# A routed 1x1 convolution on 8 cores: w1 transposed on the host, its scale applied in the activation, the late weights loaded later

## What was changed

w1 arrives from the host as (128 input channels, 2 halves, 128 outputs) and is loaded straight into the tile that the convolution reads; the tokens' activation applies the scale as well as the shift, and the first one waits for both. The fold of w1, its two transposes and the copy from PSUM are gone. The load of the late weights is issued behind the square root. The batch norm's scratch space moves to another PSUM bank, and there are ten warm-up matmuls where there were eleven.

```diff
-WARM_UP = 11
+WARM_UP = 10
...
-        ps_bn = ps_mix[:, 0:2 * NBN].rearrange("p (r b) -> p r b", r=2)
+        ps_bn = ps_logits[:, 0:2 * NBN].rearrange("p (r b) -> p r b", r=2)
...
         @block.scalar
         def _(act):
-            act.dma_start(w1_raw[:, :, :].rearrange("p k c -> p (k c)"), w1).then_inc(w1_in, 16)
-            act.dma_start(late_raw[:, :, :], w_late).then_inc(late_in, 16)
+            act.dma_start(w1T[:, :, :], w1).then_inc(w1_in, 16)
 
             act.wait_ge(bn_step, 1)
             nc.scalar.activation(bn_root[:, :], ps_bn[:, 0], ACT.Sqrt).then_inc(root_made, 1)
+            act.dma_start(late_raw[:, :, :], w_late).then_inc(late_in, 16)
...
             def token_silu(n):
                 act.wait_ge(conv_done, n + 1)
-                nc.scalar.activation(token_bank(n)[:, :], token_bank(n)[:, :], ACT.Silu, bias=shift[:, 0:1])\
+                if n == 0:
+                    act.wait_ge(bn_step, BN_STEPS)
+                nc.scalar.activation(token_bank(n)[:, :], token_bank(n)[:, :], ACT.Silu, bias=shift[:, 0:1],
+                                     scale=bn_scale[:, 0:1])\
                     .then_inc(tok_silu, 1)
...
-            dve.wait_ge(w1_in, 16)
-            nc.vector.tensor_scalar(w_scaled[:, 0:KC], w1_raw[:, :, :], bn_scale[:, 0:1], None, ALU.mult)\
-                .then_inc(w1_folded, 1)
...
-            dve.wait_ge(w1_turned, KC)
-            turned = ps_y[:, 0, 0:KC * P].rearrange("p (k c) -> p k c", k=KC)
-            nc.vector.tensor_copy(w1T[:, :, :], turned).then_inc(w1_ready, 1)
...
-            pe.wait_ge(consts_made, 4)
-            pe.wait_ge(w1_folded, 1)
-            for k in range(KC):
-                nc.tensor.transpose(ps_y[:, 0, k * P:(k + 1) * P], w_scaled[:, k], ident[:, :]).then_inc(w1_turned, 1)
...
             def conv(n):
                 if n == 0:
-                    pe.wait_ge(w1_ready, 1)
+                    pe.wait_ge(w1_in, 16)
```

More of the change, by code:

```diff
@@ L135, in moe_conv_kernel @@
         mix = sb("mix", [P, 2, CHUNK])
-        w1_raw = sb("w1_raw", [P, KC, P])
         late_raw = sb("late_raw", [P, E + CO, P])
-        w_scaled = sb("w_scaled", [P, KC + E + CO, P])
+        w_scaled = sb("w_scaled", [P, E + CO, P])
         w1T = sb("w1T", [P, KC, P])
@@ L201, in moe_conv_kernel @@
         root_made = sem("root_made")
-        w1_folded = sem("w1_folded")
-        w1_turned = sem("w1_turned")
-        w1_ready = sem("w1_ready")
         router_high = sem("router_high")
@@ L439, in _ @@
             pool.wait_ge(bn_step, SCALE_STEP)
-            nc.gpsimd.tensor_tensor(w_scaled[:, KC:], late_raw[:, :, :],
+            nc.gpsimd.tensor_tensor(w_scaled[:, :, :], late_raw[:, :, :],
                                     bn_scale[:, 1:NBN].unsqueeze(2).broadcast_to([P, E + CO, P]), ALU.mult)\
@@ L539, in _ @@
             assert bn_done == SCALE_STEP
-            dve.wait_ge(w1_in, 16)
-            nc.vector.tensor_scalar(w_scaled[:, 0:KC], w1_raw[:, :, :], bn_scale[:, 0:1], None, ALU.mult)\
-                .then_inc(w1_folded, 1)
             link(nc.vector.tensor_tensor(ps_bn[:, 0], bn_m, bn_scale[:, :], ALU.mult))
             link(nc.vector.tensor_tensor(shift[:, :], bn_b, ps_bn[:, 0], ALU.subtract))
-            dve.wait_ge(w1_turned, KC)
-            turned = ps_y[:, 0, 0:KC * P].rearrange("p (k c) -> p k c", k=KC)
-            nc.vector.tensor_copy(w1T[:, :, :], turned).then_inc(w1_ready, 1)
+            assert bn_done == BN_STEPS
             def low_late(g):
@@ L662, in _ @@
                 nc.tensor.matmul(ps_y[:, E - 1], tok_hi[:, 0, 0:P], tok_hi[:, 0], start=True, stop=True)
-            pe.wait_ge(consts_made, 4)
-            pe.wait_ge(w1_folded, 1)
-            for k in range(KC):
-                nc.tensor.transpose(ps_y[:, 0, k * P:(k + 1) * P], w_scaled[:, k], ident[:, :]).then_inc(w1_turned, 1)
             def turn_late(g):
-                pe.wait_ge(late_folded, 1)
+                if g == 0:
+                    pe.wait_ge(consts_made, 4)
+                    pe.wait_ge(late_folded, 1)
                 for i in range(GROUP):
-                    nc.tensor.transpose(ps_y[:, 1 + g, i * P:(i + 1) * P], w_scaled[:, KC + g * GROUP + i], ident[:, :])\
+                    nc.tensor.transpose(ps_y[:, 1 + g, i * P:(i + 1) * P], w_scaled[:, g * GROUP + i], ident[:, :])\
                         .then_inc(late_turned, 1)
@@ L758 @@
 SCALE_STEP = 7
+BN_STEPS = 9
 def build_program(x_shape, params_shape, w1_shape, late_shape, out_shape):
@@ L793 @@
     w_late = np.ascontiguousarray(np.concatenate([center, w3.reshape(-1, P, w3.shape[1]).transpose(1, 0, 2)], axis=1))
-    w1 = np.ascontiguousarray(L0_conv_w1)
+    w1 = np.asarray(L0_conv_w1)
+    w1 = np.ascontiguousarray(w1.reshape(w1.shape[0], -1, P).transpose(2, 1, 0))
     in_maps = [{"x": np.ascontiguousarray(x[c * images:(c + 1) * images]), "params": params, "w1": w1, "w_late": w_late}
```

## The computation

```
tokens = silu(bn1(einsum('bchw,oc->bohw', x, w1)))        # x: 32 x 256 x 80 x 80, w1: 128 x 256
logits = tokens @ router_w.T + router_b                    # 4 experts
wd     = the two largest softmax weights of each token, renormalised, else 0
ye     = silu(ebn(einsum('nc,eoc->neo', tokens, ew[:, :, :, 1, 1])))
out    = silu(bn3(einsum('bchw,oc->bohw', sum_e wd * ye, w3))) + x
```

## Where the time went without the edit

| | |
|---|---|
| time, median of 3 runs | 399.34 us (382.53 to 402.04) |
| the profiled execution | 378.74 us, span of its slowest core 377.2 us |
| busy share of the span | PE 92%, DVE 84%, POOL 81%, ACT 70% |
| the chain that ended last | PE 75%, issue 7%, POOL 6%, DVE 3%, DMA 3%, ACT 3% |
| granted TensorE clock, 9.0 to 16.7 us | 0.78 (1.00 from 0 to 9 and from 16.7 to 200 us) |
| DMA share, 0 to 9 / 9 to 16.7 / 60 to 200 us | 0.72 / 0.98 / 0.99 |
| parameters on chip, first VectorE step | 3.81 us |
| `shift` written | 7.93 us |
| first token activation | 14.04 us, behind a table load of 1.28 us |

### Profiler output for the unedited kernel

One profiled execution on the slowest core, in us unless ns is written; L12 is line 12 of the kernel. 1 busy time (PEld: TensorE's weight loads), 2 busy tenths in 40 slices (PEclk: granted clock), 3 DMA queues, 4 the chain that ended last, 5 costly groups with the idle time before them and its releaser, 6 DMA issues.

```text
span 377.2 us, 6060 instructions; the slowest of 8 cores (369.4 to 377.2 us)
## 1 busy us (share of the span) xinstructions
PE 348.4 (92%) x1231; PEld 218.8 (58%) x1231; DVE 317.6 (84%) x546; ACT 263.8 (70%) x431; POOL 307.0 (81%) x360
## 2 busy tenths in 40 slices
PE   5998999899999999999999999999999898877683
PEld 4455656556666566665656666566665566454450
DVE  3258989999889889888988988998898998889674
ACT  1465778677878778787887878778787686756551
POOL 3732979788988898898899889888998788999761
PEclk9899999999999999999999999999999999999986
DMA  7980459979999999999999999999999667868865
GB/s 187 314 280 10 118 108 203 266 132 280 249 218 247 268 219 223 271 249 209 260 261 227 226 272 223 211 279 259 190 263 237 175 100 188 194 132 186 211 165 193
DMA packets 56243, 80.17 MB, mean 213 GB/s; under 512 B 17040, under 2 KB 19216, under 8 KB 56208
## 3 DMA queue, kind: packets, MB, share of 16 engines
q1 hardware_dynamic: 42864, 54.10, 48.0%
q0 software_dynamic: 13056, 25.17, 38.1%
q10 hardware_dynamic: 288, 0.52, 0.5%
HBM read 26.76 MB, written 26.21 MB: 140 GB/s over the span
## 4 chain that ended last, share of the span: by engine, by line
PE 75%; issue 7%; POOL 6%; DVE 3%; DMA 3%; ACT 3%; SPq 1%; POOLq 1%; DVEq 0%; ACTq 0%
PE ps_tok L693 20%; PE ps_y L678 10%; PE ps_y L679 10%; PE ps_y L681 9%; PE ps_mix L737 9%; PE ps_out L737 9%; POOL acc L418 3%; PE ps_logits L709 3%; PE ps_logits L711 3%; DMA gates<-weight_T 3%; SPq L318 1%; POOL out_ring L434 1%; DVE acc L615 1%; PE ps_mix L693 1%; PE ps_out L693 1%
## 5 line engine op out<-in xcount | busy, mean ns | idle before, releaser
L489 ACT ACTIVATE ps_y<-ps_y,shift 128x512 f32<-128x512 f32 x200 | 132.1, 662 | 20.0 <-PE ps_y L681 16.2
L418 POOL TENSOR_TENSOR acc<-acc 128x1024 f32<-128x1024 f32 x50 | 141.3, 2825 | 5.0 <-DVE acc L615 5.0
L634 DVE STREAM_SHUFFLE gates<-gates 128x1024 f32<-128x1024 f32 x100 | 134.5, 1405 | 0.0
L615 DVE TENSOR_TENSOR acc<-ps_y,gates 128x1024 f32<-128x1024 f32 x100 | 119.1, 1230 | 1.6 <-ACT ps_y L489 1.1
L678 PE MATMUL ps_y<-tok_hi,wT_hi 128*128 128x512 f32 x200 | 96.6, 483 | 11.6 <-DVE acc L615 11.5
L693 PE MATMUL ps_tok<-x_ring,w1T 128*128 128x512 f32 x176 | 84.6, 604 | 5.4 <-DVE tok_lo L609 4.6
L679 PE MATMUL ps_y<-tok_hi,wT_lo 128*128 128x512 f32 x200 | 79.2, 396 | 0.0
L681 PE MATMUL ps_y<-tok_lo,wT_hi 128*128 128x512 f32 x200 | 78.8, 394 | 0.0
L434 POOL DMA_DIRECT2D out_ring<-x_ring x48 | 57.8, 1204 | 19.4 <-DVE acc L615 11.6
L427 POOL TENSOR_TENSOR mix<-acc 128x512 f32<-128x512 f32 x50 | 63.9, 1278 | 5.8 <-POOL acc L418 5.6
L474 ACT ACTIVATE ps_tok<-ps_tok,shift 128x512 f32<-128x512 f32 x44 | 29.1, 662 | 50.0 <-PE ps_tok L693 50.0
(11 more groups left out here) (74 smaller groups left out, 298.4 us busy)
## 6 DMA issues: line engine op xcount, KB each, us to landing
x_ring<-x SPq DMA_DIRECT2D x48, 512.0 KB, 5.8
out_ring<-x_ring POOLq DMA_DIRECT2D x48, 512.0 KB, 6.3
out<-out_ring SPq DMA_DIRECT2D x46, 512.0 KB, 5.7
out<-out_ring SPq DMA_DIRECT2D x8, 256.0 KB, 2.9
gates<-weight_T SPq DMA_DIRECT2D x100, 16.0 KB, 4.4
x_ring<-x SPq DMA_DIRECT2D x4, 256.0 KB, 7.8
late_raw<-w_late ACTq DMA_DIRECT2D x1, 384.0 KB, 6.6
w_raw<-w ACTq DMA_DIRECT2D x1, 128.0 KB, 2.8
```

Of the source, the lines that this page charges most:

```text
L418: nc.gpsimd.tensor_tensor(acc[:, n % 2, 0:2], acc[:, n % 2, 0:2], acc[:, n % 2, 2:4], ALU.add)\
L489: silu = nc.scalar.activation(ps_y[:, e], ps_y[:, e], ACT.Silu, bias=shift[:, 1 + e:2 + e])
L615: return nc.vector.tensor_tensor(where.rearrange("p e (h c) -> p e h c", h=2), ps_y[:, e:e + 2].rearrange("p e (h c) -> p e h c", h=2), ga ...
L634: nc.vector.stream_shuffle(rows, rows, [0] * BLOCK).then_inc(rows_spread[h], 1)
```

## Timing with the edit

The edit cost 0.66% of the run time.

The changed kernel took 379.91 us (median of 20 runs, 379.14 to 383.07); the kernel before, timed beside it, 397.55 us (20 runs, 377.04 to 424.76). What remains gives a ratio of 1.0066 (95% interval 1.0048 to 1.0084): the changed kernel is 0.66%, about 2.5 us, slower.

What follows compares the result with a forecast made beforehand. The prediction took the late weights' load, then GpSimd's fold and clearing, to hold the first logits and TensorE: the start's 3 to 5 us gain given back, about 2 us added to 399.3, so 401 us expected, range 378 to 405.

Steps and rivals of the forecast that it cites:

- Convolution 0 follows the warm-up at about 5.9 us: Kernel start, TensorE: without w1's chain the first convolution follows ten warm-up matmuls, some 3 us sooner than 9.09 us.
- The late weights land at 11 to 12.5 us: Late weights' load, issued behind the square root from about 5.9 us: lands near 11 to 12.5 us.
- The first partial sum of logits comes 0.7 to 2.2 us later: GpSimd, after folding and clearing: free for the first logits only at 19.4 to 20.9 us, against a start at 18.75.
- TensorE stops ahead of the fourth chunk's router, and the clock costs another 1 to 2 us: Fourth chunk's router: TensorE waits for VectorE's low tokens, resumes 0.7 to 2.2 us later; idle clock may add 1 to 2.
- The sum is +2 us: Whole kernel: the start's gain is given back and about 2 us are added to 399.3 us.
- The rival in which the scale slows the activation: Tokens' activation, follow-up's rival: scale makes it 0.75 against 0.66 us, 50 times, some 4 us in all; no chance given.

## Afterwards

### Why the prediction was right in its sign and its total, and where it missed

The forecast was about 2 us slower, within 2%; measured were 2.5 us, 0.66% slower (ratio 1.0066, interval 1.0048 to 1.0084). The level of 401 us was missed, at 379.91 us: it stood on 399.34 us, the median of three runs of before that lay between 382.53 and 402.04, and the range of 378 to 405 us was as wide as that. **The main cause is the later issue of the late weights' load.** GpSimd folds these weights and then clears the gates' buffer for 6.93 us before it takes the first logits, from which the experts' gates are made. The load took 10.1 us from its issue at 4.74 us, so that the clearing ended at 22.6 us instead of 17.2 (medians of the cores), and VectorE's first product with the gates came at 40.9 us instead of 36.1. With the load alone put back into its old place, the rest of the change kept, the kernel took 376.59 us instead of 379.91 and a core's span fell from 377.1 to 370.7 us. With the load left late and the gates cleared ahead of it, the span fell as far, to 370.7 us: the clearing is what the load delays.

- *Convolution 0 follows the warm-up at about 5.9 us.* It started at 7.7 us (median). Ahead of it stood the first chunk of x, which the prediction had not priced. With the late load back in front, the convolution started at 9.3 us, as before, and waited 3.32 us for x on the slowest core. With the load late and w1 still folded and turned on the chip, it also started at 9.3 us, and waited for w1's copy. So taking w1's fold, transposes and copy off the path gained nothing by itself, and taking the late load's 384 KB out of the way of x gained nothing by itself either: the 1.6 us needed both.
- *The late weights land at 11 to 12.5 us.* They landed at 14.84 us on the slowest core, although the load was issued at 4.74 us and not at the 5.9 us assumed: the issue did not wait for the square root, which started at 5.97 us. The step that failed is the time to landing: the prediction kept it near the 6.6 us of an issue at 1.51 us, when one x load had been issued ahead of it; from 4.74 us, with six ahead, it was 10.1 us, between that and the 13.5 us that the x loads of this stretch took (median). That a load from another queue shares the 16 DMA engines with the x loads fits the Trainium skill (DMA: Bandwidth & Descriptors, Queues, rings and completion order): each DMA engine takes packets from its queues in turn. The traces agree in kind, on both sides: late weights slower behind x (10.1 us instead of 6.6), and x later beside the late weights (with w1 from the host, the convolution that waits for x starts at 9.3 us instead of 7.7).
- *The first partial sum of logits comes 0.7 to 2.2 us later.* It came 3.1 us later in the median and 4.6 on the slowest core, for the same reason.
- *TensorE stops ahead of the fourth chunk's router, and the clock costs another 1 to 2 us.* This held. On the slowest core TensorE was busy for 2.96 of 9.3 us, then ran at a granted clock of 0.50 from 26 to 31 us. The two convolutions behind the stop took 3.41 and 2.30 us on the chain of waits, where later ones take 1.72: some 2.3 us for the clock. One core that kept its clock had its first product at 38.6 us, the slowest at 42.2. With w1 still turned on the chip, the load moved and VectorE's flip (below) put one place earlier, TensorE stopped for less, busy for 6.3 us of that stretch in the median of the cores instead of 4.0, and the first product came at 39.5 us rather than 40.9: the earlier convolutions deepened the stop.
- *The sum is +2 us.* Its own terms, 0.7 to 2.2 us and 1 to 2 us, make 1.7 to 4.2. The start alone lost 4.8 us at the first product with the gates. What brought part of it back was not foreseen: in the kernel before, VectorE's flip of the fifth pair, an operation on the ranks of the logits that takes 0.14 us elsewhere, stood as busy for 3.5 us on every core, near 63 us, and ended as GpSimd's sum did. In the changed kernel it happened to start 0.11 us ahead of GpSimd's DMA issue (slowest core) and was short. Put one place forward in the kernel before, and nothing else, the flip was short there too, and a core's span fell from 374.2 to 370.3 us. That is the level of the changed kernel with its load early (370.7 us), which leaves nothing for w1's part.

What the short flip was worth in the changed kernel is less than those 3.9 us. At the product of the last chunk, the load moved on the kernel before costs 3.2 us (358.2 to 361.4), the flip put forward as well gives back 2.2 (359.2), and w1 from the host costs 1.2 (360.4, the changed kernel): 2.2 us in all. These are single executions, and the last step is no larger than what executions of one kernel differ by. With the load alone moved, where the flip stayed long on each of the four cores looked at, one run took 380.27 us, no less than the changed kernel's 379.91.

So the size of the total is luck in part: the start's delay was sized too small by 2.8 us, and some 2 us came back by a wait of before that the profile's rows showed and that was not looked for. The rival in which the scale slows the activation was real in its row (0.75 instead of 0.66 us) and cost nothing that can be seen: with it, and the load early, a core's span was 370.7 us, against 370.3 without.

The other 0.7 us of a core's span lie behind the last chunk's product. The rest of the program took 16.6 us from there on the slowest core of the changed kernel, at a granted clock of 0.59 from 372 us on, and 14.4 us on core 3, whose clock stayed at 1.00 up to 372 us. Why the lower clock falls so differently there was not tried.

### What to carry to other kernels

Before a chain is shortened, look for what else its consumer waits for: the first convolution had x as its second wait, landing at nearly the same time. A load that is moved later is to be costed by the queues it then meets, and by all that stands behind it in its consumer's fixed order, here a clearing of 6.9 us that needed none of it. A start that moves by some microseconds also re-deals near-ties between engines later on, and a row whose longest instance is 25 times its median (0.14 and 3.51 us) shows where.

### What the runs showed of the hardware

- A small VectorE operation can show as busy for as long as GpSimd works: the flip for 3.51 us through GpSimd's DMA issue and sum, and casts of 16 elements for 5.67 us through GpSimd's clearing, each ending within 0.1 us of GpSimd's operation. A tensor_scalar that writes PSUM took 0.17 us in the middle of the same clearing (at 4.03 us). The Trainium skill (SBUF — State Buffer, Who interferes with whom) says that VectorE's copies, casts and tensor_scalar can, when their operands allow it, take a second pair of ports that GpSimd uses too, and that whoever comes first holds it for the whole instruction. The runs agree in part: the long operations are a tensor_scalar and two casts. But a start behind GpSimd's issue does not settle it: on core 1 of the kernel before, a flip that started 0.27 us behind such an issue (at 133.40 us) took 0.13 us, and another tensor_scalar of the same shape, 0.20 us behind one (at 293.33 us), took 0.20 us. What tells these from the long ones was not tried.
- 384 KB landed in 6.6 us when issued at 1.51 us, behind one x load, and in 10.1 us when issued at 4.74 us, behind six.
- TensorE, which waited 6.51 us for VectorE's low tokens in the changed kernel, came back on a granted clock of 0.50 (1.2 GHz), and its first convolution then took 3.62 us instead of 1.88.
